# Pre-norm attention layer with a ternary feed-forward on eight cores: the first layer norm's scaling pass moved from ScalarE to GpSimd, the key and query evacuations moved from ScalarE to VectorE

## The chip, the cores and the metric

The kernel runs on the 8 cores of one Trainium2 chip. The metric is device time in microseconds of the slowest core. Inside a core five engines run side by side, each with its own queue of instructions that it works through strictly in order: TensorE (PE, with PEld for its weight loads), VectorE (DVE), ScalarE (ACT), GpSimd (POOL) and SyncE (SP, here only a queue that starts DMAs). They meet only at semaphores. An instruction that waits holds up everything behind it on its own engine, and that is what most of this case is about.

## The reference, cut to what matters

```python
# one layer, float32; x is (2, 4096, 2048); 16 query heads, 4 key/value heads of 128
x = x + attention(layernorm(x))   # rope on q and k, distance bias, 30*tanh(s/30), causal softmax, Wo, bo
x = x + ffn(layernorm(x))         # ternary weights, silu(gate)*up, rms norm, ternary projection
# layernorm(x) = (x - mean) / sqrt(var + 1e-5) over the 2048 features
```

Only the first layer norm and the key, value and query projections behind it are touched by the change.

## The kernel before, in words

Cores 0 to 3 work on one sequence, 4 to 7 on the other. A core owns a quarter of the 4096 query rows (in four parts of 256, the **quarters** m = 0 to 3, each further down the sequence) but computes keys and values of all rows itself. Rows come in tiles of 128 (`t` = 0 to 31), two tiles make a **pair** (`u` = 0 to 15).

The way of a pair to its keys has these steps, each on another engine:

- SP loads two tiles `xt` (`load_x`), into two buffers that are free again when the tile before has been normalized (`lnout`).
- DVE takes the statistics (`statistics`, four `bn_stats` and a `bn_aggr` per tile, L812 and L815).
- POOL turns them into scale and shift (`small`, four instructions on 2 columns, L1078 to L1084).
- ACT writes the normalized tile `ln` in bf16, `Identity` with scale and bias, 2048 columns (`scale`, L682).
- SP starts DMAs that transpose `ln` into `lnfm` (and every fourth tile into `q_in` too), L1191 and L1197 (`turn`).
- PE projects: four key **pieces** (K, 256 columns each, `project`, L468) and two value pieces (V, L476) per pair; a query piece (Q, L485) per head and quarter.

Each K or Q piece is then rotated. The piece leaves its PSUM bank as bf16 `raw` (ACT, `evacuate`, L701; two `raw` buffers), PE multiplies `raw` by a permutation (`rotate`, L502), DVE multiplies the result by the sine (`turned`, L832), POOL multiplies `raw` by the cosine (L1096) and adds both (L1106, `rope`). A Q piece's `rope` is followed by the next load of `wq` on POOL (`load_wq`, L1068).

The program has three stages. The **prologue** makes the keys of pairs 0 to 3 and two Q pieces. The **attention** runs 320 steps k: quarter m has 16 heads of 2m+2 steps each, so 32, 64, 96 and 128 steps. In a step PE makes scores (L518), DVE adds the distance bias (`bias`, L846), ACT does tanh and exp (L721, L726), DVE multiplies by the causal mask in the last two steps of a head (`causal`, L858; in quarter 0 these are all steps), PE sums context and denominator (L538, L542), and at the end of a head DVE divides (`head_out`, L868, L881). The remaining pieces are spread over quarters 0 to 2 by a table (`FILL`): pieces of `FILL[k]` are projected in step k, rotated in step k+1. The layer norm of pair u runs at fixed steps, counted from the step s that projects the first K piece of pair u-1: statistics in s and s+1, `small` in s+2, `scale` in s+3 and s+4. The third stage, the feed-forward, is untouched.

What stands in a step on each engine, in this order:

```python
# PE:   scores(k+2); rotate(FILL[k-1]); project(FILL[k]); context(k)
# ACT:  tanh(k); exp(k); evacuate(FILL[k-1]); scale(LN_SCALE[k])
# DVE:  bias(k+2); turned(FILL[k-1]); head_out(k-1); statistics(LN_STAT[k]); causal(k+1)
# POOL: rope(FILL[k-1]) with load_wq; small(LN_SMALL[k])
```

Of the kernel before, what the change touches and what calls it, by code (L numbers as in the profile page):

```python
# [10 lines left out]
ALU = mybir.AluOpType  # L11
# [658 lines left out]
def act_program(e, P):  # L670
    s, b = P.s, P.b

    def scale(t):

        u, i = divmod(t, 2)
        e.wait_ge(s["lnsm"], 4 * u + 4)
        if t >= 2:
            e.wait_ge(s[f"tr{i}"], 16 * u)
            if t % 4 == 2:
                e.wait_ge(s["qin"], 16 * (t // 4 + 1))  # L680
        ls = b[f"lns{u % 2}"]
        e.activation(out=b[f"ln{i}"][:], in_=b[f"xt{i}"][:], func=AF.Identity, scale=ls[:, i:i + 1], bias=ls[:, 2 + i:3 + i]  # L682
                     ).then_inc(s["lnout"], 1)

    def evacuate(p):
        kind, a, c = p
        bank = bank_of(p)
        if kind == "V":
            e.wait_ge(s["vmm"], a + 1)
            e.activation(out=b["vtm"][:, a * GW:(a + 1) * GW], in_=part(P, bank, 0, 512), func=AF.Copy  # L690
                         ).then_inc(s["vevac"], 1)
        elif kind in "KQ":
            r = ROPED[p]
            if kind == "K":
                e.wait_ge(s["kmm"], G * a + c + 1)
            else:
                e.wait_ge(s["qmm"], H * a + c + 1)
            if r >= 2:
                e.wait_ge(s["rot"], r - 1)
                e.wait_ge(s["t1"], r - 1)  # L700
            e.activation(out=b[f"raw_{r % 2}"][:], in_=part(P, bank, 0, 256), func=AF.Copy).then_inc(s["raw"], 1)  # L701

    for u in range(2):
        scale(2 * u)
        scale(2 * u + 1)
    for u in range(4):
        for p in kv_pieces(u):
            evacuate(p)
        if u < 3:
            scale(2 * u + 4)  # L710
            scale(2 * u + 5)
    for p in PRO[24:]:
        evacuate(p)
    e.wait_ge(s["const"], 112)
    for k in range(NS):
        m, h, j = STEPS[k]
        n = 4 * width(m, j)
        u, p = b[f"u{k % 2}"], b[f"p{k % 3}"]
        a = h * 8 + j - 2 * m + 6
        e.wait_ge(s["stt"], k + 1)  # L720
        e.activation(out=u[:, 0:n], in_=u[:, 0:n], func=AF.Tanh, scale=CS, bias=b["abias_sb"][:, a:a + 1]  # L721
                     ).then_inc(s["tanh"], 1)
        e.wait_ge(s["tanh"], k + 1)
        if k >= 3:
            e.wait_ge(s["dnmm"], k - 2)
        e.activation(out=p[:, 0:n], in_=u[:, 0:n], func=AF.Exp, scale=SOFTCAP).then_inc(s["expo"], 1)  # L726
        if k:
            for q in FILL[k - 1]:
                evacuate(q)
        for t in LN_SCALE.get(k, []):  # L730
            scale(t)

    def weight_parts(k):

# [67 lines left out]
def dve_program(e, P):  # L802
    s, b = P.s, P.b

    def statistics(t):
# [8 lines left out]
        e.wait_ge(s["bnst"], 4 * t + 4)  # L814
        e.bn_aggr(out=b[f"mv{u % 2}"][:, 2 * i:2 * i + 2], in_=b[f"bst{i}"][:]).then_inc(s["mv"], 1)  # L815

    def turned(p):

        kind, a, c = p
        r = ROPED[p]  # L820
        e.wait_ge(s["rot"], r + 1)
        if kind == "K":
            sin = b[f"sink{a % 2}"]
            if c == 0:
                e.wait_ge(s[f"ktab{a % 2}"], 32 * (a // 2 + 1))
        else:
            sin = b[f"sinq{a % 2}"]
            if c == 0:
                e.wait_ge(s[f"qtab{a % 2}"], 32 * (a // 2 + 1))
        if r >= 2:  # L830
            e.wait_ge(s["rope"], r - 1)
        e.tensor_tensor(b[f"rt2{r % 2}"][:], part(P, bank_of(p), 256, 512), sin[:], ALU.mult).then_inc(s["t2"], 1)  # L832
# [52 lines left out]
    for u in range(4):  # L885
        statistics(2 * u + 2)
        statistics(2 * u + 3)
        for p in kv_pieces(u):
            if p[0] == "K":
                turned(p)  # L890
    for p in PRO[24:]:
        turned(p)
    e.wait_ge(s["const"], 112)
    bias(0)
    bias(1)
    causal(0)
    for k in range(NS):
        if k + 2 < NS:
            bias(k + 2)
        if k:  # L900
            for p in FILL[k - 1]:
                if p[0] in "KQ":
                    turned(p)
                elif p[0] == "O":
                    if p[1] % 4 == 0:
                        e.wait_ge(s[f"xin{p[1] // 4}"], 16)
                    residual(p[1], p[1], 0, pf(P, bank_of(p)))
            m, h, j = STEPS[k - 1]
            if j == 2 * m + 1:
                head_out(k - 1)  # L910
        for t in LN_STAT.get(k, []):
            statistics(t)
        if k + 1 < NS:
            causal(k + 1)
# [145 lines left out]
def pool_program(e, P):  # L1060
# [10 lines left out]
    def small(u):  # L1071
# [11 lines left out]
        e.wait_ge(s["lnsm"], 4 * u + 3)  # L1083
        e.tensor_tensor(ls[:, 2:4], v[:], ls[:, 0:2], ALU.mult).then_inc(s["lnsm"], 1)  # L1084

    def rope(p):

        kind, a, c = p
# [30 lines left out]
        load_wq(n)  # L1119
    e.wait_ge(s["lnsm0"], 1)  # L1120
    small(0)
    for u in range(4):
        small(u + 1)
        for p in kv_pieces(u):
            if p[0] == "K":
                rope(p)
    for p in PRO[24:]:
        rope(p)
    for k in range(NS + 1):
# [6 lines left out]
                    load_wo(p[1] + 4)  # L1136
        for u in LN_SMALL.get(k, []):
            small(u)
        if k == QFIRST[3] + 1:
            e.wait_ge(s["kmm"], G * NU)  # L1140
            for dc in range(4):
# [167 lines left out]
```

## Time and profile before

| | |
|---|---|
| median of 3 runs | 2681.88 us (2676.43 to 2702.7) |
| profiled execution | 2682.34 us; its slowest core, 7, spans 2680.8 us |
| spans of the cores | 2657.6 to 2680.8 us |
| prologue, until the first tanh | 0 to 160 us |
| quarters 0, 1, 2, 3 | 160 to 339, to 561, to 834, to 1165 us |
| feed-forward | 1165 to 2681 us |
| load of one `xt` tile, from issue to landing | median 6.7 us |
| mask product of quarter 0 (31 of them, 128x512) | median 0.417 us, longest 0.905 us |

All times of the trace are of core 7, in microseconds from the start of its span, which is 1.5 us shorter than the execution's own time. The profile is of one execution; it is close to the median.

### The profile page before, as it was taken

How to read it: one execution, taken by the hardware profiler on the slowest of the kernel's cores; microseconds unless marked ns; L12 is line 12 of the kernel's file. 1: busy time of each engine (PE TensorE's matmuls, PEld its weight loads, DVE VectorE, ACT ScalarE, POOL GpSimd, SP SyncE). 2: the span in 40 equal slices, each digit the busy share in tenths (PEclk: the TensorE clock that was granted, in tenths of full speed). 3: DMA queues.
4: the chain of work that ended last, by engine and by line, in shares of the span. 5: the costliest groups of instructions: out<-in, count | busy, mean ns of one | idle time of the engine just before them, and what ended most of it. 6: DMA issues, size and time to landing. Idle time of an engine off the chain costs nothing.

```text
span 2680.8 us, 41495 instructions; the slowest of 8 cores (2657.6 to 2680.8 us)
## 1 busy us (share of the span) xinstructions
PE 2341.0 (87%) x13760; PEld 1347.2 (50%) x13760; DVE 2001.4 (75%) x2122; ACT 1700.1 (63%) x1484; POOL 396.1 (15%) x611
## 2 busy tenths in 40 slices
PE   0776778877886887878899999999999999999999
PEld 0555556666674565633344444444444444444444
DVE  1345557666665566647898998989898899999996
ACT  0243556777887788874566666666666666555553
POOL 1343323322231111000000000000000000000000
PEclk9998989988999999999899999999999999999999
DMA  9797997885446654066344444444444445555552
GB/s 194 164 142 109 139 128 105 127 120 91 56 49 107 133 76 64 25 150 130 56 71 71 71 72 72 76 72 73 71 72 71 71 75 107 111 113 107 118 110 56
DMA packets 289472, 256.26 MB, mean 96 GB/s; under 512 B 222704, under 2 KB 241520, under 8 KB 285168
## 3 DMA queue, kind: packets, MB, share of 16 engines
q0 software_dynamic: 167904, 153.11, 40.6%
q1 hardware_dynamic: 121360, 100.49, 15.4%
q8 instruction: 116, 1.90, 0.3%
q14 instruction: 92, 0.75, 0.1%
HBM read 365.76 MB, written 19.92 MB: 144 GB/s over the span
## 4 chain that ended last, share of the span: by engine, by line
PE 67%; ACT 9%; DVE 7%; issue 7%; DMA 4%; SPq 3%; POOL 1%; DVEq 0%; ACTq 0%; POOLq 0%
PE pq L631 32%; PE pq L661 16%; ACT u L721 4%; ACT p L726 3%; DMA lnfm<-ln 2%; SPq L1191 2%; DVE u L846 2%; DVE bst L812 2%; PE pq L518 2%; PE pf6t L476 1%; PE pf4t L538 1%; PE pf5t L538 1%; DVE rec L868 1%; PE pf7t L476 1%; PE pf7t L493 1%
## 5 line engine op out<-in xcount | busy, mean ns | idle before, releaser
L631 PE MATMUL pq<-ln2x,aw 128*128 128x512 bf16 x4096 | 920.1, 380 | 11.5 <-DVE ln2x L990 9.8
L631 PEld LDWEIGHTS pq<-ln2x,aw 128*128 128x128 bf16 x4096 | 401.3, 98 | 471.8 <-issue 20.0
L740 ACT ACTIVATE aw<-raw 128x2048 bf16<-128x2048 bf16 x192 | 402.6, 2097 | 280.6 <-PE pq L661 179.6
L846 DVE SCALAR_TENSOR_TENSOR u<-dq_sb,pq 128x1024 f32<-128x1024 f32 x320 | 355.1, 1111 | 263.1 <-PE pq L518 184.8
L661 PE MATMUL pq<-hn,aw 128*128 128x512 bf16 x2048 | 452.5, 379 | 0.0
L922 DVE TENSOR_REDUCE wsum<-raw 128x128 f32<-128x2048 bf16 x192 | 437.6, 2279 | 0.0
L744 ACT ACTIVATE sg<-raw 128x2048 bf16<-128x2048 bf16 x192 | 398.1, 2073 | 3.8 <-DVE aw L951 3.7
L721 ACT ACTIVATE u<-u,abias_sb 128x1024 f32<-128x1024 f32 x320 | 337.3, 1054 | 71.2 <-DVE u L846 70.6
L726 ACT ACTIVATE p<-u 128x1024 bf16<-128x1024 f32 x320 | 310.8, 971 | 47.9 <-ACT u L721 1.3
L661 PEld LDWEIGHTS pq<-hn,aw 128*128 128x128 bf16 x2048 | 200.6, 98 | 227.9
L1148 POOL DMA_DIRECT2D raw<-wt x192 | 101.5, 529 | 1368.9 <-ACT sg L744 871.9
L939 DVE TENSOR_TENSOR aw<-aw,wsc 128x2048 bf16<-128x2048 bf16 x192 | 235.1, 1225 | 30.1 <-DVE wsc L928 30.1
L945 DVE TENSOR_TENSOR aw<-aw,wsc 128x2048 bf16<-128x2048 bf16 x192 | 234.9, 1224 | 13.3
L951 DVE TENSOR_TENSOR aw<-aw,sg 128x2048 bf16<-128x2048 bf16 x192 | 233.6, 1217 | 1.0 <-DVE aw L945 1.0
L783 ACT ACTIVATE hn<-pq 128x512 bf16<-128x512 f32 x128 | 75.9, 594 | 203.5 <-PE pq L631 203.4
L518 PE MATMUL pq<-qh,kfm 128*128 128x256 bf16 (+1 forms) x1280 | 185.6, 269 | 21.1 <-POOL qh L1106 13.3
L538 PE MATMUL pf5t<-p,vtm 128*128 128x256 bf16 (+1 forms) x640 | 90.4, 264 | 68.2 <-DVE p L858 37.9
L538 PE MATMUL pf4t<-p,vtm 128*128 128x256 bf16 (+1 forms) x640 | 92.8, 269 | 60.5 <-ACT p L726 31.2
L468 PE MATMUL pf6t<-lnfm,wkb 128*128 128x256 bf16 x496 | 70.7, 305 | 81.6 <-DMA lnfm<-ln 77.1
L518 PEld LDWEIGHTS pq<-qh,kfm 128*128 128x128 bf16 x1280 | 119.8, 100 | 37.9 <-issue 23.9
L682 ACT ACTIVATE ln<-xt,lns 128x2048 bf16<-128x2048 f32 x32 | 66.3, 2087 | 100.6 <-POOL lns L1084 100.6
L858 DVE TENSOR_TENSOR p<-p,mask_sb 128x512 bf16<-128x512 bf16 x128 | 57.6, 450 | 92.3 <-ACT p L726 92.1
(117 smaller groups left out, 2478.8 us busy)
## 6 DMA issues: line engine op xcount, KB each, us to landing
raw<-wt POOLq DMA_DIRECT2D x192, 512.0 KB, 5.1
xt<-x_all SPq DMA_DIRECT2D x32, 1024.0 KB, 6.7
wqh<-wq POOLq DMA_DIRECT2D x64, 512.0 KB, 7.0
wob<-wo POOLq DMA_DIRECT2D x28, 512.0 KB, 9.3
x1s<-x1h SPq DMA_DIRECT2D x32, 256.0 KB, 4.8
x1l<-x1s SPq DMA_DIRECT2D x16, 512.0 KB, 5.1
out_fm<-obuf SPq DMA_DIRECT2D x32, 256.0 KB, 3.4
x1h<-x_ofm SPq DMA_DIRECT2D x4, 1024.0 KB, 28.0
```

The lines of the kernel that those rows point to most:

```text
L518: mm = e.matmul(scores_psum(P, k)[:, i * w:(i + 1) * w], b["kfm"][:, g * T + sk * 128: g * T + sk * 128 + 128], b[f"qh{(H * m + h) % 4}"][ ...
L538: e.matmul(acc[:, 256 - w: 256], b["vtm"][:, sk * GW + g * 128: sk * GW + g * 128 + 128], pk[:, i * w:(i + 1) * w], start=(sk == 0), stop= ...
L631: m = e.matmul(pf(P, g % 4), chunk(P, blk, c), ln2x(P, c, tc), start=(c == 0), stop=(c == DC - 1))
L661: m = e.matmul(pf(P, 2 * (db % 2) + tc), chunk(P, k, c), hnh(P, hc, tc), start=(hc == 0), stop=(hc == NH2 - 1))
L721: e.activation(out=u[:, 0:n], in_=u[:, 0:n], func=AF.Tanh, scale=CS, bias=b["abias_sb"][:, a:a + 1]).then_inc(s["tanh"], 1)
L726: e.activation(out=p[:, 0:n], in_=u[:, 0:n], func=AF.Exp, scale=SOFTCAP).then_inc(s["expo"], 1)
L740: e.activation(out=b[f"aw{k % 4}"][:].rearrange("p (q r j) -> p q r j", q=4, r=4), in_=w4, func=AF.Abs, scale=2.0).then_inc(s["wabs"], 1)
L744: e.activation(out=b[f"sg{k % 2}"][:].rearrange("p (q r j) -> p q r j", q=4, r=4), in_=w4, func=AF.Sign).then_inc(s["wsgn"], 1)
L846: e.scalar_tensor_tensor(b[f"u{k % 2}"][:, 0:4 * w].rearrange("p (i n) -> p i n", i=4), b["dq_sb"][:].rearrange("p (i n) -> p i n", i=4)[: ...
L922: e.reduce_sum(b[f"wsum{k % 2}"][:].unsqueeze(2), b[f"raw{k % 3}"][:].rearrange("p (q j r) -> p j q r", q=4, r=4), axis=AX.XY, apply_absol ...
L939: e.tensor_tensor(a3, a3, scale_of(k), ALU.is_gt).then_inc(s["wmask"], 1)
L945: e.tensor_tensor(a3, a3, scale_of(k), ALU.mult).then_inc(s["wmul"], 1)
```

## The change

ACT loses both jobs. The scaling pass of the first layer norm goes to POOL, right behind the small instructions that make its factors. Inside a step it stands behind the ropes and `small`. The K and Q pieces leave their banks on DVE (`unturned`, an instruction that the listings call CAST), ahead of the bias of that step. V pieces stay on ACT. PE and SP keep their order.

```diff
 def act_program(e, P):
-    def scale(t):
-        ...
-        e.activation(out=b[f"ln{i}"][:], in_=b[f"xt{i}"][:], func=AF.Identity, scale=ls[:, i:i + 1], bias=ls[:, 2 + i:3 + i]
-                     ).then_inc(s["lnout"], 1)
     def evacuate(p):
...
-        elif kind in "KQ":
-            ...
-            e.activation(out=b[f"raw_{r % 2}"][:], in_=part(P, bank, 0, 256), func=AF.Copy).then_inc(s["raw"], 1)
...
-        for t in LN_SCALE.get(k, []):
-            scale(t)
 def dve_program(e, P):
+    def unturned(p):
+        kind, a, c = p
+        r = ROPED[p]
+        if kind == "K":
+            e.wait_ge(s["kmm"], G * a + c + 1)
+        else:
+            e.wait_ge(s["qmm"], H * a + c + 1)
+        if r >= 2:
+            e.wait_ge(s["rot"], r - 1)
+            e.wait_ge(s["t1"], r - 1)
+        e.tensor_copy(b[f"raw_{r % 2}"][:], part(P, bank_of(p), 0, 256)).then_inc(s["raw"], 1)
...
     for u in range(4):
         statistics(2 * u + 2)
         statistics(2 * u + 3)
-        for p in kv_pieces(u):
-            if p[0] == "K":
-                turned(p)
+        unturned(("K", u, 0))
+        for c in range(G):
+            if c + 1 < G:
+                unturned(("K", u, c + 1))
+            turned(("K", u, c))
...
     for k in range(NS):
+        if k:
+            for p in FILL[k - 1]:
+                if p[0] in "KQ":
+                    unturned(p)
         if k + 2 < NS:
             bias(k + 2)
 def pool_program(e, P):
+    def scale(t):
+        u, i = divmod(t, 2)
+        if i == 0:
+            e.wait_ge(s["lnsm"], 4 * u + 4)
+        if t >= 2:
+            e.wait_ge(s[f"tr{i}"], 16 * u)
+            if t % 4 == 2:
+                e.wait_ge(s["qin"], 16 * (t // 4 + 1))
+        ls = b[f"lns{u % 2}"]
+        e.tensor_scalar(b[f"ln{i}"][:], b[f"xt{i}"][:], ls[:, i:i + 1], ls[:, 2 + i:3 + i], ALU.mult, ALU.add
+                        ).then_inc(s["lnout"], 1)
...
     for u in range(4):
         small(u + 1)
+        scale(2 * u + 2)
+        scale(2 * u + 3)
         for p in kv_pieces(u):
             if p[0] == "K":
                 rope(p)
...
         for u in LN_SMALL.get(k, []):
             small(u)
+        for t in LN_SCALE.get(k, []):
+            scale(t)
```

On POOL in quarter 0, where pair 5 is normalized, this stood before (`raw_0` and `raw_1` are the two raw buffers, `lns1` the factors of pair 5):

```order
L1078 TENSOR_SCALAR lnv1_85<-mv1_84 128x2
L1080 TENSOR_TENSOR lns1_86<-lnv1_85,mhalf_87 128x2
L1082 TENSOR_SCALAR lnv1_85<-mv1_84 128x2
L1084 TENSOR_TENSOR lns1_86<-lnv1_85,lns1_86 128x2
L1096 TENSOR_TENSOR rt11_69<-raw_1_66,cosk0_97 128x256
L1106 TENSOR_TENSOR kfm_47<-rt11_69,rt21_70 128x256
L1096 TENSOR_TENSOR rt10_67<-raw_0_65,cosq0_57 128x256
L1106 TENSOR_TENSOR qh3_74<-rt10_67,rt20_68 128x256
L1068 DMA wqh0_61<-wq 128x16x128
L1096 TENSOR_TENSOR rt11_69<-raw_1_66,cosk0_97 128x256
L1106 TENSOR_TENSOR kfm_47<-rt11_69,rt21_70 128x256
```

And this stands there now:

```order
L1075 TENSOR_TENSOR lns1_86<-lnv1_85,lns1_86 128x2
L1100 TENSOR_TENSOR rt11_69<-raw_1_66,cosk0_97 128x256
L1110 TENSOR_TENSOR kfm_47<-rt11_69,rt21_70 128x256
L1100 TENSOR_TENSOR rt10_67<-raw_0_65,cosq0_57 128x256
L1110 TENSOR_TENSOR qh3_74<-rt10_67,rt20_68 128x256
L1059 DMA wqh0_61<-wq 128x16x128
L1087 TENSOR_SCALAR ln0_95<-xt0_93,lns1_86 128x2048
L1100 TENSOR_TENSOR rt11_69<-raw_1_66,cosk0_97 128x256
L1110 TENSOR_TENSOR kfm_47<-rt11_69,rt21_70 128x256
L1087 TENSOR_SCALAR ln1_96<-xt1_94,lns1_86 128x2048
```

Between the factors and the first pass there are now two ropes and a load; between the two passes there is another rope.

On ACT in quarter 2, at the head that normalizes pair 14 (`u` is the score tile before tanh, `p` behind exp):

```order
L701 ACTIVATE raw_1_66<-pf7t 128x256
L721 ACTIVATE u0_49<-u0_49,abias_sb_55 128x1024
L726 ACTIVATE p2_53<-u0_49 128x1024
L682 ACTIVATE ln0_95<-xt0_93,lns0_82 128x2048
L721 ACTIVATE u1_50<-u1_50,abias_sb_55 128x1024
L726 ACTIVATE p0_51<-u1_50 128x1024
L682 ACTIVATE ln1_96<-xt1_94,lns0_82 128x2048
L721 ACTIVATE u0_49<-u0_49,abias_sb_55 128x1024
```

Of these eight only the tanh and exp rows are left. On DVE at the same head this stands now, where the two CAST rows are the new ones:

```order
L782 BN_STATS bst0_79<-xt0_93 128x6 x4
L785 BN_AGGR mv0_80<-bst0_79 128x2
L798 CAST raw_0_65<-pf6t 128x256
L829 SCALAR_TENSOR_TENSOR u0_49<-dq_sb_54,pq4 128x1024
L815 TENSOR_TENSOR rt20_68<-pf6t,sink1_100 128x256
L851 RECIPROCAL rec1_76<-pf5t 128x256
L864 TENSOR_TENSOR cst1_78<-pf5t,rec1_76 128x256
L782 BN_STATS bst1_83<-xt1_94 128x6 x4
L785 BN_AGGR mv0_80<-bst1_83 128x2
L798 CAST raw_1_66<-pf7t 128x256
L829 SCALAR_TENSOR_TENSOR u1_50<-dq_sb_54,pq4 128x1024
```

Each CAST stands ahead of a bias, and behind whatever DVE still had to do of the step before, the statistics among it.

## Rows read from the trace of the kernel before

**Rows 1.** The page: busy time, share of the span and instructions of each engine.

```profile
PE 2341.0 (87%) x13760; PEld 1347.2 (50%) x13760; DVE 2001.4 (75%) x2122; ACT 1700.1 (63%) x1484; POOL 396.1 (15%) x611
```

**Rows 2.** Windows: length; busy PE, PEld, DVE, ACT, POOL; PE clock; DMA share; GB/s.

```profile
160.00:339.00 179.00, 134.71 (x1037) 98.81 (x1038) 103.80 (x164) 85.94 (x111) 68.77 (x95) 0.90 0.96 129
...
339.00:368.00 29.00, 16.39 (x140) 13.30 (x138) 16.76 (x26) 11.04 (x13) 9.35 (x14) 0.82 0.90 95
...
427.00:460.00 33.00, 32.58 (x263) 25.23 (x261) 22.30 (x28) 25.72 (x33) 10.71 (x13) 0.94 0.84 139
...
706.00:729.00 23.00, 14.10 (x115) 10.92 (x113) 15.89 (x25) 16.72 (x18) 6.70 (x11) 0.85 0.55 77
...
729.00:834.00 105.00, 91.85 (x789) 72.28 (x788) 69.98 (x84) 89.82 (x101) 26.65 (x33) 1.00 0.38 42
...
834.00:1165.00 331.00, 254.77 (x2024) 186.58 (x2022) 202.88 (x221) 263.32 (x270) 41.23 (x55) 0.97 0.49 87
```

**Rows 3.** Waits of ACT in quarters 1 and 2: us, times, longest.

```profile
ACT ln L682 <- POOL lns L1084: 32.2, 7, 8.4
```

**Rows 4.** Timeline of quarter 2, normalizing pair 14: start, duration, what, idle before.

```profile
641.44 2.46 DVE L812 BATCH_NORM_STATS2 bst<-xt 128x6 f32<-128x512 f32 x4
...
644.18 1.21 DVE L846 SCALAR_TENSOR_TENSOR u<-dq_sb,pq 128x1024 f32<-128x1024 f32 x1
...
649.86 2.09 ACT L682 ACTIVATE ln<-xt,lns 128x2048 bf16<-128x2048 f32 x1 [8.42 <-POOL lns L1084]
...
654.34 1.01 PE L538 MATMUL pf4t<-p,vtm 128*128 128x256 bf16 x4 [5.39 <-ACT p L726]
```

**Rows 5.** Groups: line, engine, shapes, count, busy, mean ns, idle before.

```profile
L701 ACT ACTIVATE raw<-pf7t 128x256 bf16<-128x256 f32 x61 | 23.0, 377 | 51.0 <-PE pf7t L485 25.6 <-PE pf7t L468 24.0 <-PE pf6t L502 1.4
...
L832 DVE TENSOR_TENSOR rt<-pf7t,sinq 128x256 f32<-128x256 f32 x36 | 15.0, 418 | 0.6 <-PE pf7t L502 0.6
...
L1096 POOL TENSOR_TENSOR rt<-raw,cosk 128x256 f32<-128x256 bf16 x64 | 43.5, 679 | 164.3 <-ACT raw L701 144.9 <-DMA sink<-sin_fm 19.1
...
L1084 POOL TENSOR_TENSOR lns<-lnv,lns 128x2 f32<-128x2 f32 x16 | 3.1, 195 | 2.4
```

**Rows 6.** Timeline of the prologue, pair 3's norm beside pair 2's key pieces.

```profile
113.35 4.08 ACT L682 ACTIVATE ln<-xt,lns 128x2048 bf16<-128x2048 f32 x2 [4.17 <-POOL lns L1084]
...
117.83 0.37 PE L502 MATMUL pf6t<-raw,rot_pt_sb 128*128 128x256 bf16 x1 [4.15 <-ACT raw L701]
...
121.30 0.52 SPq L1168 DMA_DIRECT2D xt<-x_all  x1
...
122.85 0.27 PE L502 MATMUL pq<-raw,rot_pt_sb 128*128 128x256 bf16 x1
...
127.20 2.46 DVE L812 BATCH_NORM_STATS2 bst<-xt 128x6 f32<-128x512 f32 x4
```

**Rows 7.** Timeline of quarter 0: norms of pairs 5 and 7, K pieces behind them.

```profile
177.46 2.09 ACT L682 ACTIVATE ln<-xt,lns 128x2048 bf16<-128x2048 f32 x1 [0.40 <-POOL lns L1084]
...
181.14 1.25 POOL L1068 DMA_DIRECT2D wqh<-wq  x1
...
204.16 3.57 PE L468 MATMUL pf6t<-lnfm,wkb 128*128 128x256 bf16 x16 [6.08 <-DMA lnfm<-ln]
...
269.23 2.09 ACT L682 ACTIVATE ln<-xt,lns 128x2048 bf16<-128x2048 f32 x1 [0.40 <-POOL lns L1084]
...
272.96 1.26 POOL L1068 DMA_DIRECT2D wqh<-wq  x1
```

**Rows 8.** Waits for DMAs: PE's in quarter 0, DVE's at the start of quarter 1.

```profile
PE pf7t L468 <- DMA lnfm<-ln: 10.0, 2, 8.4
...
DVE cst L881 <- DMA ctxs<-cst: 8.0, 1, 8.0
```

**Rows 9.** Timeline of quarter 0: a rope's addition and a mask product.

```profile
217.45 0.72 POOL L1106 TENSOR_TENSOR kfm<-rt,rt 128x256 bf16<-128x256 f32 x1 [4.70 <-DVE rt L832]
...
217.56 0.90 DVE L858 TENSOR_TENSOR p<-p,mask_sb 128x512 bf16<-128x512 bf16 x1
```

More of the change, by code:

```diff
@@ L671, in act_program @@
     s, b = P.s, P.b
-    def scale(t):
[L675 to L681, printed above, removed]
-        e.activation(out=b[f"ln{i}"][:], in_=b[f"xt{i}"][:], func=AF.Identity, scale=ls[:, i:i + 1], bias=ls[:, 2 + i:3 + i]
-                     ).then_inc(s["lnout"], 1)
     def evacuate(p):
@@ L691, in evacuate @@
                          ).then_inc(s["vevac"], 1)
-        elif kind in "KQ":
[L693 to L700, printed above, removed]
-            e.activation(out=b[f"raw_{r % 2}"][:], in_=part(P, bank, 0, 256), func=AF.Copy).then_inc(s["raw"], 1)
-    for u in range(2):
-        scale(2 * u)
-        scale(2 * u + 1)
     for u in range(4):
@@ L708, in act_program @@
             evacuate(p)
-        if u < 3:
-            scale(2 * u + 4)
-            scale(2 * u + 5)
     for p in PRO[24:]:
@@ L887, in dve_program @@
         statistics(2 * u + 3)
-        for p in kv_pieces(u):
-            if p[0] == "K":
-                turned(p)
-    for p in PRO[24:]:
-        turned(p)
+        unturned(("K", u, 0))
[3 more added lines that the diff above has]
+            turned(("K", u, c))
+    unturned(PRO[24])
+    unturned(PRO[25])
+    turned(PRO[24])
+    turned(PRO[25])
     e.wait_ge(s["const"], 112)
@@ L1121, in pool_program @@
     small(0)
+    scale(0)
+    scale(1)
     for u in range(4):
         small(u + 1)
+        scale(2 * u + 2)
+        scale(2 * u + 3)
         for p in kv_pieces(u):
```

## The prediction, made before the changed kernel ran

> **What bounds the kernel now.** The page comes first [rows 1]: no engine is busy all through, PE 87%, DVE 75%, ACT 63%. The change touches nothing behind 1165 us, so I split what lies ahead of it by windows [rows 2]. In quarter 0 the DMA engines are busy 0.96 of the time and no engine more than three quarters: the way of a pair from its load to its transposed tile is the limit there. In quarters 1 and 2 the heads fall in two kinds. Seven contain the scaling pass of a pair (the first four, the fifth, ninth and thirteenth head of quarter 1, the first, fifth and ninth of quarter 2); their windows last 29, 22, 17 and 16 us, and 25, 27 and 23 us (the first and the last of these seven stand in the rows). The other 12 heads of quarter 1 share 222 - 84 = 138 us, 11.5 each, as in the window from 427, three heads in 33 us. The other 13 heads of quarter 2 share 273 - 75 = 198 us, 15.2 each. So the seven cost 84 - 4 x 11.5 = 38 us and 75 - 3 x 15.2 = 29 us more than heads without a pass. In quarter 3 ACT is busy 263 of 331 us, which is nearest to a bound.
>
> Why the seven are dear is seen in the timeline of pair 14 [rows 4]. DVE takes statistics at 641.44, its bias and sine come late, so the rope on POOL is late, the load of `wq` and the four small instructions are behind it, and ACT, which has its pass next in program order, sits 8.42 us. The bias that the next tanh needs was written from 644.18 to 645.4, long before; tanh waits behind the pass. PE starves 5.39 us and comes back at half speed (its four products into the context sum take 1.01 us, and the clock of such a window is 0.85 where it is 1.00 from 729 on [rows 2]). Over both quarters ACT waits 32.2 us, 7 times, for POOL's factors [rows 3].
>
> **Quarters 1 and 2, the pass leaves ACT.** Both the head-of-line wait (32.2 us) and 14 passes of 2.09 us (29 us) go from ACT [rows 3, 4]. POOL has room there, and the transposed tiles are wanted only 12 or more steps later, so nobody waits for the pass itself. What stays of the 67 us: the 8.0 us in the first window in which DVE waits for the store of a context tile [rows 8], and the statistics on DVE (2.7 us a tile, two tiles a pair). Leaving out the 8, 59 us can be gained at most. I take 70% of it, **-41 us**; bounds -29 (half, if PE waits at the statistics as before) and -55 us.
>
> **The evacuations leave ACT.** One costs ACT 0.377 us [rows 5]. On DVE none like it is in the trace; the nearest row is the sine product, also from PSUM and 256 columns, 0.418 us [rows 5], and I take 0.4. Quarter 2: 32 pieces, 12 us off ACT. In heads without a pass ACT is busy 89.8 of 105 us, PE 91.9 [rows 2], so I count half, **-6 us** (0 to -12). Quarter 3: 14 pieces, 5.3 us, in the stretch where ACT limits, **-5 us** (0 to -10, as ACT also stood behind PE there for some). Quarter 1: PE is busy 32.6 of 33 us in such a window [rows 2], ACT relief buys nothing, and DVE's 32 x 0.4 = 13 us are partly in the chain behind statistics and mask: **+2 us** (0 to +5). Queued behind each new wait on DVE is the bias of two steps ahead. It needs scores that PE makes only after it has finished the piece, so the wait for the piece adds nothing; only the copy's own 0.4 us does.
>
> **How long is a pass on POOL?** No row shows a long instruction with one input. The two-input product takes 679 ns for 256 columns and 195 ns for two [rows 5], so 1.9 ns a column, 4.1 us for 2048 columns with two inputs. This pass has one input tile (the factors are one number per partition) and two operations. Half the slope gives 0.2 + 1.95 = 2.15 us. I take 2.5 us, near the lower end because only one stream is read, with 2.0 (ACT's own is 2.09 [rows 4]) to 4.2 as the range.
>
> The Trainium skill, "GPSIMD Engine Reference", section Engine selection, advises the vector engine for elementwise work, "~2× slower for 2-input ops", and calls one-input operations roughly line rate; by that the pass would take an estimated 1.9 us and the sum come out some 4 us lower than mine. By its two-input price of 4497 ns for 2048 float32 values the sum would be some 27 us higher; the slope of the row agrees with that price for two inputs, and no row shows one input.
>
> **Prologue.** A pair goes round in this order: statistics, factors, two passes on ACT from 113.35 to 117.4, only then the evacuations of pieces K0 and K1, which PE has finished (it waits 4.15 us for them), K2 rotated at 122.85, and the statistics of the next pair at 127.20 behind K3 [rows 6]. Now DVE copies K0 and K1 as soon as its statistics are done, PE does K2 and K3 under the pass, and the next wait is another: `raw_0` comes free for K2 only when POOL has multiplied K0 by the cosine, behind the passes: 113.2 + 2 x 2.5 + 0.7 + 0.4 = 119.3 against 122.85. That is 3.5 us per pair, but the load of the second tile is issued at 121.3 [rows 6] and lands at 128.0 by its median of 6.7 us (the table of the profile), and its statistics began at 127.20 + 2.7 = 129.9: only 2 us can be pulled in, so pairs 3 and 4 keep 0.5 to 2 us each and the last pair, behind which no load counts, its full 3.5: **-6 us**. At 4.2 us a pass it is 0, at 2.0 it is -8.
>
> **Quarter 0 pays.** The first pass of a pair stood on ACT, ready as soon as the factors were. On POOL two ropes and the load of `wq` stand between. For pair 5 ACT began at 177.46, POOL's load ends at 181.14 + 1.25 = 182.4: 5 us later. For pair 7: 269.23 against 272.96 + 1.26 = 274.2, again 5 us [rows 7]. For pair 6 it is 1.5 us (one rope), for pair 8 nothing (no piece in that step). Behind the pass are SP's load and transposes and then PE, which already waited 6.08 us for the tiles of pair 5 [rows 7] and 10.0 us for those of pairs 6 and 7 [rows 8], so nothing covers this: 5 + 1.5 + 5 = 11.5 us, plus 0.4 per pass longer than ACT's. Against it, ACT's passes no longer delay a tanh there (up to 2 us each, eight times, mostly hidden), and a late transpose may land faster with fewer transfers ahead of it. I take **+9 us** (0 to +16).
>
> **POOL and DVE in each other's way.** In [rows 9] the mask product, which reads two tiles of SBUF, starts 0.1 us into a rope addition and takes 0.90 instead of its median 0.417 (the table): it ended 0.3 us behind the addition. A 2.5 us pass can hold a mask product up to that long. Quarter 0 has a mask product every 5.6 us, quarter 1 one in 6.9, quarter 2 one in 8.5: 22 passes x 2.5 / 7 are 8 meetings of 1.25 us on average, 10 us, half of them on the path: **+5 us** (+2 to +14, as it grows with the square of the pass).
>
> **The sum.** -41 - 6 - 5 + 2 - 6 + 9 + 5 = -42 us. Against the profiled execution's 2682.3 us, which is 0.5 above the median, **2640 us**, 1.6% faster.
>
> **Rivals.**
> Rival A, another engine takes the place of ACT: PE and DVE, with 221 and 177 busy of 273 us in quarter 2, and the statistics then hold as much as ACT did. For it speaks that PE's waits for the mask are often waits for a DVE that has statistics or a reciprocal ahead; against it the 8.42 us in which ACT had a tanh ready. Only half of the dear heads' excess comes back and the evacuations bring nothing: -29 + 2 - 6 + 12 + 5 = -16, 2666 us.
> Rival B, slower than before: the pass on POOL is far longer than the two-input slope says. Per us of pass beyond 2.5 the prologue loses 3.5 us, quarter 0 about 4, and the meetings with the mask grow from 5 to some 16 at 4.2 us and 32 at 6. At 4.2 us: prologue 0, quarter 0 +16, meetings +16, together -50 + 32 = -18, still 2664. At 6 us it is +6 + 23 + 32 - 50 = +11, 2693 us. It decides from about 5.5 us on, 2.6 ns a column, above the 1.9 of the two-input row.
> Rival C, more than I count: DVE's statistics hide once ACT flows on, 55 us of the 59 come back and quarter 0 loses only what the ropes take: -55 - 8 - 8 - 6 + 7 + 3 = -67, 2615 us.
>
> **How the numbers follow.** Forecast 0.60 (2625 to 2655), rival A or the 4.2 us pass 0.22, rival B 0.08, rival C 0.10. The range holds 8 in 10 when it reaches from 2613 to 2668. About 1% is what a measurement of this kernel can tell from no change: faster by over 1% (below 2655) is the forecast, C, and a small part of A: 0.70; within 1% 0.22; slower 0.08.
>
> **What would show it.** Right: the pass on POOL at 2 to 3 us; no wait of ACT for POOL; the heads that carried a pass at 13 to 18 us; quarter 0 longer by some 10 us, its first K piece of pair 5 later behind the pass than 26.7 us before; the two last quarters each shorter by 5 to 35 us; mask products of up to 3 us. Wrong: a pass above 4 us; PE waiting at the seven heads as long as now, for DVE; a prologue that ends no earlier than 160 us because the second load decides; or quarter 0 longer by 20 us and more.

## The result, and the profile after

The changed kernel takes 2689.66 us (median of 16 runs), the kernel before 2682.78 in the same comparison. The ratio is **1.0032, 95% interval 1.0018 to 1.0046**: 0.3% slower, where 2640 us was forecast, 1.6% faster. (A core can be disturbed in some executions, so that a median may stand well above most runs; ratios here leave those executions out, which leaves two of e3 and three or more of every other kernel, and experiments are compared by their ratios.) The profiled execution took 2691.25 us; all rows of it are of its slowest core, 5.

ACT did lose its work. On the page after the change (busy time, share, instructions) it is busy 102 us less than in [rows 1], DVE 55 and POOL 66 us more:

```profile
PE 2339.0 (87%) x13760; PEld 1347.6 (50%) x13760; DVE 2056.4 (76%) x2250; ACT 1598.4 (59%) x1324; POOL 462.1 (17%) x643
```

Where the time went is best read by stages. The table gives their lengths in us. A quarter begins with its first tanh, and quarter 3 ends with its last; for each boundary the median over the eight cores is taken, in the one profiled execution of each kernel, and the lengths are the differences of these medians. Another way of averaging the cores moves a single length by up to 3 us, so a difference of 1 or 2 us in one stage says little. Later sections come back to the table. "Pass" is e1, "copies" e2, "shadow" e5, "gate" e9, "early" e8.

| | before | after | pass | copies | shadow | gate | early |
|---|---|---|---|---|---|---|---|
| prologue | 161.0 | 155.1 | 153.6 | 152.2 | 153.1 | 153.7 | 153.4 |
| quarter 0 | 177.7 | 188.8 | 188.1 | 179.6 | 192.6 | 194.8 | 173.7 |
| quarter 1 | 213.3 | 210.9 | 197.0 | 220.3 | 199.0 | 211.3 | 193.9 |
| quarter 2 | 271.1 | 272.1 | 258.1 | 283.5 | 260.7 | 272.0 | 256.0 |
| quarter 3 | 326.6 | 332.5 | 326.9 | 335.7 | 327.0 | 332.3 | 330.7 |
| ratio | 1 | 1.0032 | 0.9901 | 1.0068 | 0.9937 | 1.0044 | 0.9834 |

After the change the prologue is 5.9 us shorter, quarter 0 11.1 longer, quarters 1 and 2, for which -41 - 6 + 2 = -45 us were forecast, 1.4 shorter together, quarter 3 5.9 longer.

In quarter 0 PE's waits for the transposed tiles (L468) grew from 16.1 us [rows 7, rows 8] to 29.8:

```profile
PE pf7t L468 <- DMA lnfm<-ln: 19.6, 2, 12.7
...
PE pf6t L468 <- DMA lnfm<-ln: 10.2, 1, 10.2
```

The waits of PE over quarters 1 and 2 after the change (us, times, longest) have a new leader. The rotation of a piece (L502) waits for DVE's copy (L798), 62.7 us in 38 waits; before the change the same wait, then for ACT (L701), was 22.1 us in 16 waits, and in e1, further down, it is 11.3 us. After, then before:

```profile
PE pf6t L502 <- DVE raw L798: 32.7, 21, 2.9
PE pf7t L502 <- DVE raw L798: 30.0, 17, 4.5
PE pf4t L538 <- DVE p L841: 10.2, 11, 2.0
PE pf5t L538 <- DVE p L841: 9.1, 9, 2.9
```

```profile
PE pf6t L502 <- ACT raw L701: 18.2, 11, 5.9
...
PE pf7t L502 <- ACT raw L701: 3.9, 5, 2.1
```

And ACT, which no longer waits for POOL's factors [rows 3], now waits for the bias instead, 207.4 us from the first tanh to the end of quarter 2, where it was 31.5 us before. After, then before:

```profile
ACT u L693 <- DVE u L829: 207.4, 98, 16.1
```

```profile
ACT u L721 <- DVE u L846: 31.5, 30, 8.4
```

How the copy comes late shows in the timeline of the place of [rows 4] (pair 14, core 5 after; start, duration, engine, what, idle time before it):

```profile
641.05 2.46 DVE L782 BATCH_NORM_STATS2 bst<-xt 128x6 f32<-128x512 f32 x4
...
643.86 0.42 DVE L798 CAST raw<-pf6t 128x256 bf16<-128x256 f32 x1
...
644.43 0.27 PE L502 MATMUL pf6t<-raw,rot_pt_sb 128*128 128x256 bf16 x1 [2.06 <-DVE raw L798]
...
645.85 1.75 DVE L851 RECIPROCAL rec<-pf5t 128x256 f32<-128x256 f32 x1
...
648.04 2.46 DVE L782 BATCH_NORM_STATS2 bst<-xt 128x6 f32<-128x512 f32 x4
...
650.85 0.42 DVE L798 CAST raw<-pf7t 128x256 bf16<-128x256 f32 x1
...
651.42 0.27 PE L502 MATMUL pf7t<-raw,rot_pt_sb 128*128 128x256 bf16 x1 [1.92 <-DVE raw L798]
...
652.50 1.15 ACT L693 ACTIVATE u<-u,abias_sb 128x1024 f32<-128x1024 f32 x1 [4.45 <-DVE u L829]
...
656.99 4.24 POOL L1087 TENSOR_SCALAR ln<-xt,lns 128x2048 bf16<-128x2048 f32 x2 [0.24 <-POOL lns L1075]
...
657.19 2.12 DVE L841 TENSOR_TENSOR p<-p,mask_sb 128x512 bf16<-128x512 bf16 x1 [1.55 <-ACT p L698]
...
659.23 0.41 DVE L798 CAST raw<-pf6t 128x256 bf16<-128x256 f32 x1
...
659.79 0.27 PE L502 MATMUL pf6t<-raw,rot_pt_sb 128*128 128x256 bf16 x1 [2.62 <-DVE raw L798]
```

The piece is finished, and the copy stands behind 2.7 us of statistics at 641.05 and again at 648.04, and at 657.19 behind a mask product that takes 2.12 us beside POOL's pass. Each time PE stands at the rotation, and in PE's program the context products and the next projection are behind it. So the stall of [rows 4] (8.42 us of ACT, 5.39 of PE) is gone, and three smaller ones of PE stand in its place.

### The profile page after: what moved, and what is told of

Same layout as the page of the kernel before. It is cut to its first block, busy times and chain, and to the rows that moved or that the text cites. A ratio compares the mean times of both kernels' runs of the same rounds, so it can differ in the third digit from the quotient of the medians.

```text
span 2689.7 us, 41479 instructions; the slowest of 8 cores (2667.9 to 2689.7 us)
## 1 busy us (share of the span) xinstructions
PE 2339.0 (87%) x13760; PEld 1347.6 (50%) x13760; DVE 2056.4 (76%) x2250; ACT 1598.4 (59%) x1324; POOL 462.1 (17%) x643
## 4 chain that ended last, share of the span: by engine, by line
PE 66%; DVE 10%; ACT 7%; issue 6%; DMA 5%; SPq 4%; POOL 1%; DVEq 0%; ACTq 0%; POOLq 0%
PE pq L631 32%; PE pq L661 16%; ACT p L698 3%; SPq L1201 3%; DVE rec L851 3%; ACT u L693 3%; DVE u L829 2%; DMA lnfm<-ln 2%; DVE bst L782 2%; PE pq L518 2%; PE pf7t L468 1%; PE pf4t L538 1%; PE pf6t L468 1%; PE pf7t L493 1%; PE pf6t L476 1%
## 5 line engine op out<-in xcount | busy, mean ns | idle before, releaser
L468 PE MATMUL pf6t<-lnfm,wkb 128*128 128x256 bf16 x496 | 75.4, 317 | 94.9 <-DMA lnfm<-ln 91.7
L782 DVE BATCH_NORM_STATS2 bst<-xt 128x6 f32<-128x512 f32 x128 | 78.9, 679 | 62.9 <-DMA xt<-x_all 62.7
L468 PEld LDWEIGHTS pf6t<-lnfm,wkb 128*128 128x128 bf16 x496 | 54.9, 113 | 110.4 <-issue 96.9
## 6 DMA issues: line engine op xcount, KB each, us to landing
x1s<-x1h SPq DMA_DIRECT2D x32, 256.0 KB, 4.6
out_fm<-obuf SPq DMA_DIRECT2D x32, 256.0 KB, 4.3
```

## The experiments

All run on eight cores. They ran in four sets (e1 to e4, e5 to e8, e9 to e12, e13 and e14), each with the kernel before run beside it, and the ratio is always to that one. The brackets hold the 95% interval. The question after the result was which half of the change eats the gain, and by what.

### e1 and e2: each half alone

e1 keeps the pass on POOL and gives the moves back to ACT; e2 the other way round.

```diff
# e1, against the changed kernel
 def act_program: evacuate(p)
+        elif kind in "KQ":
+            ... e.activation(out=raw_{r % 2}, in_=part(P, bank, 0, 256), func=AF.Copy)
 def dve_program:
-                if p[0] in "KQ":
-                    unturned(p)
# e2, against the changed kernel
 def act_program:
+        for t in LN_SCALE.get(k, []):
+            scale(t)
 def pool_program:
-        for t in LN_SCALE.get(k, []):
-            scale(t)
```

> The layer norm's pass runs on POOL as in the changed kernel, but ACT moves every key and query piece out of its bank again, as before. Theory A (the copies in DVE's queue eat the gain: in quarters 1 and 2 PE's rotation waits 62.7 us for them in the changed kernel): the rotation's waits fall back to some 14 us in quarter 2, quarters 1 and 2 together become 25 to 40 us shorter than in the kernel before, quarter 0 stays 16 us longer, and the time is about 2660 us, 0.990 to 0.994 of the kernel before. Theory B (the pass on POOL itself eats it, by the lock with DVE's mask product and by delaying POOL's products for keys and queries): the time is that of the changed kernel, 1.002 to 1.006. Theory C (ACT's relief is worth little, since another engine sets the pace): 0.998 to 1.001.

> The other half alone: DVE moves the key and query pieces out, and the pass stays on ACT. Theory A (the copies eat the gain): PE's rotation waits some 60 us for DVE in quarters 1 and 2, ACT still carries the pass, and the time is 1.006 to 1.014 of the kernel before, slower than the changed kernel. Theory B (the pass on POOL eats the gain): quarter 0 is back at its 179 us and the time is 0.990 to 0.997. Theory C (neither matters by itself): 0.999 to 1.002.

e1: **0.9901 (0.9867 to 0.9936)**. e2: **1.0068 (1.0041 to 1.0094)**. Both times are what theory A had; quarter 0 of e1 grew less than the 16 us expected. The pass on POOL alone is worth 1%, the copies on DVE alone lose 0.7%. The stages say more: the pass gives -16.3 and -13.0 us in quarters 1 and 2 and +10.4 in quarter 0; the copies cost +7.0, +12.4 and +9.1 in quarters 1 to 3 alone, and +13.9, +14.0 and +5.6 on top of the pass. Either half alone makes the prologue 7 to 9 us shorter; they don't add up there. PE's waits of e1 over quarters 1 and 2:

```profile
PE pf5t L538 <- DVE p L851: 19.8, 14, 3.0
PE pf4t L538 <- DVE p L851: 18.0, 14, 2.9
PE pf6t L502 <- ACT raw L689: 8.4, 10, 2.3
...
PE pf7t L502 <- ACT raw L689: 2.9, 5, 0.9
```

The length of each head (from its first tanh to that of the next head, median over the cores) shows where the pass pays and where the copies cost. In e1 the seven heads of quarters 1 and 2 that contain a pass shrink from 149.3 to 119.5 us together, and the 25 others stay (335.6 and 334.4). In the changed kernel the seven have 133.4 us and the others have grown to 351.4: the copies take back half of the gain in the seven heads, and as much again in the others, where the prediction had counted on a gain.

### e3: DVE's copies in the prologue only

The attention of e1, the prologue of the changed kernel.

```diff
# against e1, prologue
 act:  for p in kv_pieces(u):
-            evacuate(p)
+            if p[0] == "V":
+                evacuate(p)
 dve:  + unturned(...) as in the changed kernel
```

> The pass on POOL, DVE's copies only ahead of the attention, where the prologue became 4 us shorter; in the attention ACT moves the pieces out. Theory A: as with the pass on POOL alone, less 2 to 6 us from the prologue, 0.988 to 0.992 of the kernel before, and if the prologue's 4 us come from the pass leaving ACT and not from the copies, no difference from it. Theory B: 1.001 to 1.005. Theory C: 0.997 to 1.000.

**0.9907 (0.9866 to 0.9948)**, not to be told from e1; prologue 154.9 us against 153.6 in e1. The copies bring nothing to a prologue that has the pass on POOL, and do no harm there.

### e4: the copy ahead of statistics and mask

```diff
# against the changed kernel, DVE, step k
-        if k:
-            for p in FILL[k - 1]: ... unturned(p)
         if k + 2 < NS:
             bias(k + 2)
         ...
             head_out(k - 1)
+        for p in FILL[k]: ... unturned(p)
         for t in LN_STAT.get(k, []):
             statistics(t)
         if k + 1 < NS:
             causal(k + 1)
```

> The changed kernel with DVE's copies of the attention moved ahead of the layer norm's statistics and of the mask product of the next step; nothing else differs. Theory A, with the place in the queue as its cause: PE's waits for the copies in quarters 1 and 2 fall from 62.7 us to under 25 us and the time to 0.993 to 0.998 of the kernel before; but a copy then stands waiting for PE's projection at DVE's head, so that the mask product behind it comes later, and if that costs as much the ratio stays at 1.003 or rises to 1.010. Theory B: the ratio stays at 1.003, whatever PE's waits for the copies do.

**1.0114 (1.0070 to 1.0158)**: worse. The waits for the copies did not fall below 25 us as expected, and the case of the copy standing at DVE's head came instead. Quarter 0 grew to 205.4 us, 17 over the changed kernel's: DVE's copies stand 65.4 us there waiting for a piece (41.1 in the changed kernel), and PE waits 21.6 us for the sine products queued behind them (5.8). Quarters 1 to 3 stayed where they were (212.8, 272.9, 331.6). PE's waits over quarters 1 and 2 show an exchange:

```profile
PE pf7t L502 <- DVE raw L798: 36.1, 15, 5.9
PE pf5t L538 <- DVE p L841: 18.3, 14, 3.0
PE pf4t L538 <- DVE p L841: 15.6, 14, 3.1
PE pf6t L502 <- DVE raw L798: 14.6, 11, 1.9
```

The rotation waits 50.7 us instead of 62.7, the context products for the mask 33.9 instead of 19.3. The copy still meets the reciprocal: one rotation waits 3.63 us for a copy that starts at 666.37, behind a reciprocal and a division from 664.18 on. In these two quarters the two waits add up to 84.6 us here and 82.0 in the changed kernel: this order on DVE chooses which of PE's waits is paid, not whether.

### e5 and e9: DVE's time, and PE's wait for it, apart

ACT moves the pieces, as in e1. In the attention DVE makes a shadow copy at the place of the real one. In e9 PE's rotation also waits for the shadow.

```diff
# e5 against e1, DVE
+                if p[0] in "KQ":
+                    unturned(p)          # ahead of bias(k + 2)
 unturned(p): same waits for kmm/qmm, rot, t1, then
+        e.tensor_copy(shadow[n % 2], dq_sb[:, 0:256]).then_inc(shadow, 1)
# e9 against e5, PE, rotate(p)
         e.wait_ge(s["raw"], r + 1)
+        if p not in PRO:
+            e.wait_ge(s["shadow"], r + 1 - PROPED)
```

> The pass on POOL and the pieces moved out by ACT, as in e1 (0.990). In addition DVE, at the place in the attention where the changed kernel copies a piece, waits for the same things (the piece, its raw buffer) and copies 256 columns of a constant tile of SBUF to a tile that nobody reads: DVE's time and DVE's waits as in the changed kernel, but PE's rotation never waits for DVE. Nothing of the computation changes. Theory 1 (the 13 thousandths between e1 and the changed kernel are PE's rotation waiting for a busy DVE): 0.990 to 0.993. Theory 2 (they are DVE's own time and waits, which delay bias, sine and mask): 1.000 to 1.004.

> e5 with one wait more: in the attention PE's rotation of a piece waits for ACT's move of the piece, as in e5, and also for DVE's shadow copy, which nobody needs. So PE meets DVE's queue exactly where it does in the changed kernel, while ACT still does the work. Theory 1 (what e5 leaves unexplained of the changed kernel's loss, 0.994 against 1.003, is PE standing still behind DVE's queue): 1.000 to 1.004, with some 30 us of PE's waits for DVE in each of quarters 1 and 2. Theory 2 (it comes from elsewhere, such as DVE reading the piece's bank or POOL's products coming later): 0.992 to 0.996.

e5: **0.9937 (0.9916 to 0.9958)**. e9: **1.0044 (1.0031 to 1.0056)**, with quarters 1 to 3 at 211.3, 272.0 and 332.3 us where the changed kernel has 210.9, 272.1 and 332.5. e5 lies just above the range of theory 1 and far below that of theory 2; e9 lies half a thousandth above the range of theory 1. One added wait, for a tile that nobody reads, brings back what is lost in quarters 1 to 3. PE's waits over quarters 1 and 2, e9 first, then e5:

```profile
PE pf6t L507 <- DVE shadow L819: 35.6, 23, 4.2
PE pf7t L507 <- DVE shadow L819: 30.6, 18, 3.7
PE pf4t L543 <- DVE p L862: 10.1, 10, 1.4
PE pf5t L543 <- DVE p L862: 9.1, 8, 2.8
```

```profile
PE pf5t L540 <- DVE p L859: 28.6, 13, 11.1
PE pf4t L540 <- DVE p L859: 19.4, 14, 3.2
PE pf6t L504 <- ACT raw L691: 8.6, 10, 2.3
...
PE pf7t L504 <- ACT raw L691: 3.5, 6, 1.0
```

DVE's time and its own waits cost 2.0 + 2.6 + 0.1 us in quarters 1 to 3 (e5 against e1); PE standing behind DVE's queue costs 12.3 + 11.3 + 5.3 us (e9 against e5).

Two qualifications. In quarter 0 the imitation is poor: it has 192.6 us in e5 and 194.8 in e9, where the changed kernel and e1 have 188.8 and 188.1. So the agreement of the whole times, 1.0044 and 1.0032, isn't the evidence; the agreement of quarters 1 to 3 is. Why quarter 0 differs stays open. And the shadow copy isn't the real one: it reads SBUF, takes 0.29 us as a median (0.42 for the real one), and four of the 110 in e9 took over 1 us, up to 2.42, all beside a pass on POOL. The split between DVE's own time and PE's wait is therefore good to some us, not to tenths.

### e6 and e7: the rotation behind the next projection

```diff
# PE, step k; e6 against the changed kernel, e7 against e1
-            for p in FILL[k - 1]:
-                rotate(p)
-        for p in FILL[k]:
-            project(p)
+        todo = [K and Q pieces of FILL[k - 1]]
+        for p in FILL[k]:
+            while any(bank_of(q) == bank_of(p) for q in todo):
+                rotate(todo.pop(0))
+            project(p)
+        for q in todo:
+            rotate(q)
```

> The changed kernel, in which PE rotates a piece behind the projection of the next piece where the banks allow it, so that 1.8 us of work cover the wait for DVE's copy. Theory 1 (PE's wait for the copy): in the steps with a piece behind the piece the wait vanishes; those are about half of all, so the ratio falls from 1.003 to 0.995 to 0.999. Theory 2 (DVE's own time): 1.001 to 1.006. The rotation itself comes later, and with it DVE's sine and the bank for the next piece, which by either theory can give 2 to 5 us back.

> The pass on POOL, the pieces moved out by ACT, and PE's rotation behind the next projection as in e6. It is the same edit where PE's waits for the copy are small (6.5 us in quarter 2 of e1). Both theories: 0.988 to 0.993, within 3 thousandths of e1; if it falls as much as e6 does against the changed kernel, the edit of e6 says nothing of DVE's copies.

e6: **1.0061 (1.0044 to 1.0078)**. e7: **0.9938 (0.9910 to 0.9966)**. I had expected a gain from e6 and there is none, and e7 is 4 thousandths above e1, where at most 3 were expected. In quarters 1 to 3 it takes 8.2 us off the changed kernel, but 6.3 off e1 too, so only 2 of it have to do with the copies: pieces are sparse (194 of the 320 steps have none), a piece often has no projection behind it, and the rotation still waits 51.2 us in quarters 1 and 2. In quarter 0 the edit costs 11.1 and 8.5 us, as rope, sine and the new head's query come later: PE's wait for POOL's query piece there is 25.0 us in e6 where it was 14.8.

### e8, e10, e11 and e14: the place of the pass

```diff
# ln_steps(); e8 against e1, e11 against the kernel before, e14 against the changed kernel
-        scale.setdefault(s + 3, []).append(2 * u)
-        scale.setdefault(s + 4, []).append(2 * u + 1)
+        scale.setdefault(s + 2, []).append(2 * u)
+        scale.setdefault(s + 3, []).append(2 * u + 1)
# e10 against e8: both at s + 2
```

> As e1, but each tile's pass stands one step earlier on POOL: the first directly behind the small instructions that make its factors, the second a step later. Theory Q (quarter 0 became 10 us longer because ropes and the load of wq stand between the factors and the pass): quarter 0 is 180 to 184 us long instead of 188, and the time 0.986 to 0.989. Rival (it is longer because POOL is slower to get through pass and ropes together, or because the transposes wait for something else): quarter 0 stays within 2 us of 188 and the ratio within 0.989 to 0.992.

> e8 with the second pass early too: both passes of a pair stand directly behind the small instructions on POOL, as in the changed kernel's prologue. If quarter 0 is still limited by the way of a pair, it falls from 174 to 168 to 172 us and the ratio from 0.983 to 0.980 to 0.982. Against it: the ropes behind them wait 4 us instead of 2, and PE already waits 20.4 us there for POOL's query pieces in e8; if that decides, quarter 0 is 174 to 180 us and the ratio 0.983 to 0.987.

> The kernel before, pass on ACT and all, with only the places of the pass one step earlier, as in e8. If the gain of e8 over e1 (7 thousandths) is a matter of the schedule alone, this gives 0.992 to 0.996. If ACT, standing at its head for POOL's factors, pays for the earlier place with more waiting (32 us before), the ratio is 0.999 to 1.010: then the early place is to be had only with the pass on POOL.

> The changed kernel with each pass one step earlier on POOL, as in e8. If the place of the pass is the cause of the longer quarter 0 here too, quarter 0 falls from 189 to 174 to 178 us and the ratio from 1.003 to 0.996 to 0.998, while PE's waits for DVE's copies in quarters 1 and 2 stay at some 60 us. If they feed on one another (a rotation that waits delays the ropes, and these the passes), the gain is smaller: 0.999 to 1.002.

e8: **0.9834 (0.9814 to 0.9854)**, 2634.7 us, the fastest kernel of the study. It is better than theory Q had it. Quarter 0 is 173.7 us, 14.4 under e1 and 4 under the kernel before. PE's waits for the transposed tiles in quarter 0 fill three rows in e1 (pairs 5, 6 and 7; 26.6 us) and two in e8 (13.2 us), first e1, then e8; pair 7's is gone. The ropes behind the earlier pass do come later: PE's wait for POOL's query pieces in quarter 0 is 20.4 us, where e1 has 15.3. (Quarter 3 is 3.8 us longer in e8 than in e1 by the table, 2 us by the median of the cores' own lengths, which no experiment explains.)

```profile
204.72 3.57 PE L468 MATMUL pf6t<-lnfm,wkb 128*128 128x256 bf16 x16 [9.52 <-DMA lnfm<-ln]
...
253.77 3.57 PE L468 MATMUL pf7t<-lnfm,wkb 128*128 128x256 bf16 x16 [10.00 <-DMA lnfm<-ln]
...
300.59 3.57 PE L468 MATMUL pf7t<-lnfm,wkb 128*128 128x256 bf16 x16 [7.09 <-DMA lnfm<-ln]
```

```profile
198.70 3.57 PE L468 MATMUL pf6t<-lnfm,wkb 128*128 128x256 bf16 x16 [5.08 <-DMA lnfm<-ln]
...
248.83 3.49 PE L468 MATMUL pf7t<-lnfm,wkb 128*128 128x256 bf16 x16 [8.16 <-DMA lnfm<-ln]
```

e10: **0.9858 (0.9839 to 0.9878)**. Both passes together are too much: quarter 0 is 183.2 us, even more than its rival theory had, and no experiment shows why. e11: **1.0069 (1.0053 to 1.0084)**. On ACT the early place costs: ACT's waits for the factors from 160 to 840 us are 89.2 us where the kernel before has 43.2:

```profile
ACT ln L682 <- POOL lns L1084: 89.2, 11, 10.9
```

So the early place is to be had only with the pass on POOL, which makes the factors itself and doesn't stand waiting for them. e14: **0.9982 (0.9968 to 0.9996)**. The changed kernel's quarter 0 falls from 188.8 to 175.6 us with it; quarters 1 and 2 stay at 210.3 and 271.9, and PE's waits for the copies in them at 65.4. The early place gives 5.0 thousandths here and 6.7 between e1 and e8, so the two faults of the changed kernel are nearly independent.

### e12: the pass twice

```diff
# against e1, POOL, scale(t)
+        e.tensor_scalar(ln, xt, ...).then_inc(s["twice"], 1)
+        e.wait_ge(s["twice"], t + 1)
         e.tensor_scalar(ln, xt, ...).then_inc(s["lnout"], 1)
```

> e1, but POOL does every pass twice (the same values into the same tile, the second counts), so each tile keeps POOL 2.06 us longer. It prices POOL's time, 32 passes: if POOL's time is covered in quarters 1 and 2 and costs only where the way of a pair limits (prologue 8 passes, quarter 0 some 8), the loss is 8 x 2 + 8 x 2 = at most 32 us, without quarters 1 and 2 changing by over 4 us: 0.996 to 1.002. If a pass in DVE's way costs on the path too, quarters 1 and 2 grow by 5 to 20 us and the ratio is 1.003 to 1.010.

**0.9966 (0.9953 to 0.9978)**. With 2.2 us more per tile the prologue grows by 14.1 us, quarter 0 by 1.0, quarter 1 by 1.9, and quarter 2 not at all. So POOL's time is nearly free in the attention; what quarter 0 pays for is the step in which the pass stands, not its length.

### e13: ACT's time per piece

```diff
# against e1, ACT, behind the move of each piece of the attention
+                e.activation(out=shadow[n % 2], in_=dq_sb[:, 0:256], func=AF.Copy).then_inc(shadow, 1)
```

> e1 (pass on POOL, ACT moves the pieces out), and behind each piece that it moves in the attention ACT copies 256 columns of a constant tile once more, to a tile that nobody reads: 0.38 us of ACT's time per piece, 110 pieces, nothing else. If ACT's time counts as much as the prediction took (half of it in quarter 2, all of it in quarter 3, none in quarter 1), quarter 2 grows by 6 us and quarter 3 by 5, and the ratio rises from 0.990 to 0.994. If ACT's time is covered once the pass has left it, all quarters stay within 2 us and the ratio is 0.989 to 0.992: then the moves had nothing to give on ACT.

**0.9912 (0.9892 to 0.9932)**, not to be told from e1. The profile has 110 of these copies in 44.8 us, and the four quarters grew by 0.5 + 1.6 + 1.7 + 2.2 = 6.0 us, not clear of what averaging the cores can do: at most about an eighth of ACT's added time is on the path. If taking time away works like adding it, which no run shows, freeing ACT of the moves had about that to give at most.

## Why the prediction was wrong

The pass was read nearly rightly; the copies were forecast as a gain and are the loss. By its steps, with stage differences over eight cores:

- **Queued behind the copy: the step that failed.** The prediction looked at what waits behind DVE's new instruction ("the bias of two steps ahead") and concluded that "the wait for the piece adds nothing; only the copy's own 0.4 us does". That half holds for its size: e5, with copy and wait on DVE, costs 4.7 us in quarters 1 to 3 (and 4.5 in quarter 0) for 110 copies. It didn't look at who waits for the copy, and at what stands ahead of it on DVE: statistics of 2.7 us, a reciprocal with its division of 2.2, a mask product. PE's rotation waits for it, and everything of PE behind that. The term was -6 - 5 + 2 = -9 us; measured are +13.9 + 14.0 + 5.6 = +33.5, of which e9 against e5 gives 28.9 to PE's wait. This is 42 of the 52 us between the forecast change of the attention and prologue, -42, and the measured one, +9.7. The profile of before had the warning: PE already waited for ACT's move, 4.15 us in [rows 6] and 22.1 us in quarters 1 and 2, and the prediction itself named statistics as what makes DVE late [rows 4].
- **What ACT's relief is worth.** Half of ACT's time in quarter 2 and all of it in quarter 3 were counted. e13 finds an eighth at most. ACT busy for 80% of quarter 3 [rows 2] isn't ACT on the path.
- **Quarters 1 and 2, the pass.** The mechanism was right: no wait of ACT for POOL is left, and e1 shortens them by 29.3 us, nearly all of it in the seven heads that contain a pass. (Those of quarter 1 are its first, fifth, ninth and thirteenth; the prediction's list reads otherwise, its sums are right.) The size was off: -41 was taken, with a bound of -29, and that bound is what came. The seven heads last 13 to 20 us in e1 and 14 to 22 in the changed kernel, where 13 to 18 were forecast. What stays in e1 is PE's wait for the mask product on DVE, 37.8 us against 44.8 before.
- **Length of the pass.** 2.5 us taken, 2.056 measured:

```profile
L1087 POOL TENSOR_SCALAR ln<-xt,lns 128x2048 bf16<-128x2048 f32 x32 | 65.7, 2056 | 3.0 <-POOL lns L1075 2.6
```

  The Trainium skill, "GPSIMD Engine Reference", section Engine selection, calls one-input operations roughly line rate, by the prediction an estimated 1.9 us; the trace's 2.06 us is 8% above. Rival B had its place right in one stage only: e12 shows that a longer pass costs e1 14.1 / 2.2 = 6.4 us per us in the prologue, where 3.5 was said, and next to nothing in quarter 0, where 4 was said.
- **Quarter 0.** +9 us forecast, +11.1 measured, +10.4 by the pass alone. The cause given, ropes and the load of `wq` between factors and pass, is borne out by e8: one step earlier gives 14.4 us, and PE's waits for the tiles follow (16.1 us before, 26.6 in e1, 13.2 in e8, while quarter 0 has 177.7, 188.1 and 173.7). For pair 5 the working holds by itself: counted from the first tanh of the slowest core, 5 after and 7 before, the pass begins at 22.3 us instead of 17.1, so 5.2 later, and the first K piece 3.9 later. The K piece is thus 25.4 us behind the pass, where the prediction's sign wanted more than the 26.7 before. That e12 is harmless there speaks against counting it in us of delay. Which us of the delay matters in quarter 0 stays open.
- **Prologue.** -6 forecast, -5.9 measured, and the wait named there is in the trace: a copy at 120.49 waits 1.90 us for POOL's cosine product of K0, which stands behind the passes. But e1 is 7.4 and e2 8.8 us shorter than before, so the copies give nothing on top of the pass, and that the number came out is in part luck.
- **POOL and DVE in each other's way.** Mask products are held and take up to 2.12 us, and their sum over 128 rose from 57.6 to 65.2 us, by 7.6. Forecast were 10 us, half on the path. No experiment isolates the share on the path; in e12, with twice the passes, quarters 1 and 2 grew by 1.8 us in sum, so it is small.
- **Rival A** came nearest by its words, "another engine takes the place of ACT", and missed the price: it let the evacuations bring nothing, not cost 33 us. Its 2666 us is nearer to the 2690 measured than the forecast's 2640, but still faster than before.

## What to carry to other kernels

When a short instruction moves to another engine, list three queues: what stands behind it there, what stands ahead of it there, and what stands behind the instruction that waits for it. The third is where 110 copies of 0.42 us on DVE, which cost little by themselves, turned into some 29 us of PE. Try each half of a two-part change by itself: here one was worth 1%, and the other lost 1.3% on top of it. A long instruction whose result is wanted much later belongs on the idle engine, and then its place in the program is worth tuning again (another 0.7% here), since the place that was right for the old engine was set by the old engine's queue.

## What the runs showed of the hardware

- A mask product with both inputs in SBUF that starts beside a pass on POOL is held until the pass ends: started 0.20 us into a pass, it took 2.12 us instead of a median of 0.418; in e1 the longest took 2.81 us. After the change eight products started inside a pass, and seven of them ended 0.27 or 0.28 us after its end, wherever in the pass they had started; the eighth, started 0.07 us before the pass ended, ended 0.28 us after the POOL instruction that followed it.

```profile
L841 DVE TENSOR_TENSOR p<-p,mask_sb 128x512 bf16<-128x512 bf16 x128 | 65.2, 509 | 47.9 <-ACT p L698 47.9
```

  The Trainium skill, "SBUF — State Buffer", section Who interferes with whom, says that a vector operation with two SBUF inputs and a GpSimd operation that reads SBUF take turns for a whole instruction; the 2.12 us agree, as the first of the two passes lasts until 2.05 us after its start.
- The pass of 128x2048, float32 to bf16, with multiply and add, takes 2.05 us on POOL and 2.09 on ACT [rows 4].
- A copy of 128x256 float32 to bf16 on DVE that reads PSUM took 0.407 to 0.426 us in all 128 cases, beside POOL's passes or not. The same copy from SBUF, the shadow of e9, took 0.29 us as a median, but up to 2.42 us beside POOL's passes.
